# A transformer layer on eight cores: other staging buffers for the first group's values, and another order of the values in memory

**Profile.** The page is one execution under the profiler, slowest core; times in us unless marked ns, Lnnn a source line. Parts: engine busy times, 40 slices in busy tenths (PEclk is TensorE's granted clock), DMA queues, the critical chain, the costliest instruction groups (busy, mean ns, idle before and its releaser), DMA issues.

```text
span 3806.8 us, 48509 instructions; the slowest of 8 cores (3798.8 to 3806.8 us)
## 1 busy us (share of the span) xinstructions
PE 3692.4 (97%) x18304; PEld 1721.5 (45%) x18304; DVE 1314.9 (35%) x1576; ACT 1079.1 (28%) x1333; POOL 303.1 (8%) x428
## 2 busy tenths in 40 slices
PE   6799999999999999999989999999999999999998
PEld 3344444444444444444434444444444444444443
DVE  3142222321077777777781013700000000012125
ACT  2122221222077777777771001310000000000003
POOL 1000000000011111111120010100000000000000
PEclk9899999999999999999999999999999999999999
DMA  9643323333632223321226564774444343445356
GB/s 203 138 143 93 107 79 93 118 93 84 158 59 51 49 47 59 62 51 37 59 33 106 85 103 89 144 141 80 75 78 78 72 83 67 86 77 90 68 103 229
DMA packets 129298, 349.30 MB, mean 92 GB/s; under 512 B 44080, under 2 KB 68784, under 8 KB 106544
## 3 DMA queue, kind: packets, MB, share of 16 engines
q0 software_dynamic: 38016, 192.95, 29.8%
q1 hardware_dynamic: 91056, 153.25, 12.9%
HBM read 488.77 MB, written 50.33 MB: 142 GB/s over the span
## 4 chain that ended last, share of the span: by engine, by line
PE 90%; DMA 3%; ACT 3%; DVE 2%; issue 1%; another core or an unknown queue 0%; POOL 0%; ACTq 0%; DVEq 0%; SPq 0%; POOLq 0%
PE pp L547 23%; PE pp L309 11%; PE pp L463 11%; PE pp L366 11%; PE pp L296 10%; PE pp L556 9%; PE pp L432 2%; PE pp L433 2%; PE pp L407 2%; PE pp L406 2%; PE pp L280 2%; ACT pex L681 1%; DMA VDR<-kvst 1%; ACT q L657 1%; DMA yout<-oqr 1%
## 5 line engine op out<-in xcount | busy, mean ns | idle before, releaser
L547 PE MATMUL pp<-attn,slabs 128*128 128x512 bf16 x4096 | 886.9, 379 | 3.2 <-DMA slabs<-wgd 3.2
L681 ACT ACTIVATE pex<-pp,bsb 128x1024 bf16<-128x1024 f32 (+1 forms) x576 | 593.7, 1040 | 228.8 <-PE pp L407 133.7
L547 PEld LDWEIGHTS pp<-attn,slabs 128*128 128x128 bf16 x4096 | 400.6, 98 | 486.0 <-issue 5.8
L366 PE MATMUL pp<-xto,wq 128*128 128x512 bf16 x2048 | 531.7, 379 | 19.3 <-ACT q L657 19.3
L815 DVE TENSOR_TENSOR acc<-acc,pex 128x1024 f32<-128x1024 f32 x392 | 480.4, 1225 | 128.9 <-ACT pex L681 117.0
L309 PE MATMUL pp<-xnt,wk 128*128 128x512 bf16 x2048 | 452.4, 382 | 26.3 <-ACT kvst L624 26.3
L463 PE MATMUL pp<-ring,attn 128*128 128x512 bf16 x2048 | 446.4, 379 | 0.0
L556 PE MATMUL pp<-ring,x 128*128 128x512 bf16 x2048 | 442.2, 379 | 0.0
L296 PE MATMUL pp<-wv,xnt 128*128 128x512 bf16 x1792 | 400.5, 379 | 0.0
L873 DVE SCALAR_TENSOR_TENSOR x<-pp,bsb,silst 128x512 bf16<-128x512 f32 x64 | 48.0, 751 | 826.1 <-PE pp L547 826.1
L309 PEld LDWEIGHTS pp<-xnt,wk 128*128 128x128 bf16 x2048 | 200.1, 98 | 265.1 <-issue 33.0
(11 more groups left out here) (88 smaller groups left out, 2215.9 us busy)
## 6 DMA issues: line engine op xcount, KB each, us to landing
xs<-xb SPq DMA_DIRECT2D x64, 1024.0 KB, 9.8
slabs<-wgd POOLq DMA_DIRECT2D x64, 1024.0 KB, 8.3
wq<-wqd POOLq DMA_DIRECT2D x32, 1024.0 KB, 10.8
ring<-wdd POOLq DMA_DIRECT2D x64, 512.0 KB, 6.5
ring<-w3d POOLq DMA_DIRECT2D x64, 512.0 KB, 6.4
yout<-oqr SPq DMA_DIRECT2D x28, 512.0 KB, 5.8
wv<-wvd POOLq DMA_DIRECT2D x16, 512.0 KB, 28.0
wk<-wkd POOLq DMA_DIRECT2D x8, 1024.0 KB, 63.3
```

The costliest lines, as they stand in the source:

```text
L366: mm = t.matmul(pp[:, bank, :], wq[:, h, i, :], xto[:, 16 * half:16 * half + 16, 32 * i:32 * (i + 1)], start=(i == 0), stop=(i == IC - 1))
L547: mm = t.matmul(pp[:, bank, :], slabs[:, s % 8, i, :], attn[:, i, tok], start=(i == 0), stop=(i == IC - 1))
L681: s.activation(pex[:, n % 3, 0:w], src[:, 0:w], AF.Exp, bias=bsb[:, SHIFT_COL:SHIFT_COL + 1]).then_inc(s_exp, 1)
```

**Timings so far.**

| what | value |
|---|---|
| time, three runs | 3806.32, 4142.14, 4284.44 us |
| the profiled execution's own time | 3808.38 us |
| its span, slowest core (core 5) | 3806.8 us |
| spans of the eight cores | 3798.8 to 3806.8 us |
| granted clock of TensorE, mean of each core | 0.992 to 0.994 |
| TensorE busy | 3692.4 us (97%) |
| VectorE busy | 1314.9 us (35%) |
| ScalarE busy | 1079.1 us (28%) |
| DMA packets, all / under 512 B | 129298 / 44080 |

**Task.**

```
h   = layernorm(x)
q, k, v = split(h @ w_qkv.T, (4096, 1024, 1024))
a   = softmax(causal(q k^T / sqrt(128))) v          # 4 query heads share one k, v head
x   = x + layernorm(a @ w_dense.T)
u, g = split(layernorm(x) @ w12.T + b12)            # 4096 each
x   = x + layernorm((silu(u) * g) @ w3.T + b3)
```

**Patch.** The eight value parts of group 0 are copied to eight buffers `vst0` of their own, in the 8 KB that lie under the second half of the input buffer `xs` of block 5; the load of block 5 therefore waits for the eight stores. ScalarE's copies of group 0's values and of its first four key parts wait for no store. `VDR` changes from [head, group, 128, 4, 128] to [block, 128, 1024]: a store of a value part writes 128 rows of 1 KB where it wrote 512 pieces of 256 B, and a load of `vsl` reads 512 pieces of 256 B where it read 128 rows of 1 KB.

```diff
-    VDR = nc.dram_tensor("VDR", [KVH, NG, 128, 4, 128], BF16).ap()
+    VDR = nc.dram_tensor("VDR", [NBLK, 128, 1024], BF16).ap()
...
+    vst0 = sb("vst0", [128, 8, 512], BF16, 144 * KB)
...
         def evict_kv(e):
             s.wait_ge(s_acc, e + 1)
-            if e >= 4:
-                s.wait_ge(s_kvst[e % 4], 16 * (e // 4))
+            if e < 8:
+                s.activation(vst0[:, e, :], pp[:, e % 4, :], AF.Copy).then_inc(s_ev, 1)
+                return
+            if e >= 12:
+                s.wait_ge(s_kvst[e % 4], 16 * (e // 4 - 2))
             s.activation(kvst[:, e % 4, :], pp[:, e % 4, :], AF.Copy).then_inc(s_ev, 1)
...
         def store_v(b, h):
             e = ev_v(b, h)
             sy.wait_ge(s_ev, e + 1)
-            sy.dma_start(VDR[4 * h:4 * h + 4, b // 4, :, b % 4, :].rearrange("k p d -> p k d"),
-                         kvst[:, e % 4, :].rearrange("p (k d) -> p k d", k=4)).then_inc(s_kvst[e % 4], 16)
+            if e < 8:
+                sy.dma_start(VDR[b][:, 512 * h:512 * (h + 1)], vst0[:, e, :]).then_inc(s_vst0[e], 16)
+            else:
+                sy.dma_start(VDR[b][:, 512 * h:512 * (h + 1)], kvst[:, e % 4, :]).then_inc(s_kvst[e % 4], 16)
...
                 if g == 0 and h == 4:
                     store_own(4)
-                    sy.wait_ge(s_tr, 8)
+                    for e in range(8):
+                        sy.wait_ge(s_vst0[e], 16)
                     load_x(5)
...
         for e in range(4):
-            sy.wait_ge(s_kvst[e], 16 * 32)
+            sy.wait_ge(s_kvst[e], 16 * 30)
...
-                sy.dma_start(vsl[:, g, :, :], VDR[kv, g]).then_inc(s_kv[g], 16)
+                sy.dma_start(vsl[:, g, :, :],
+                             VDR[4 * g:4 * g + 4, :, 128 * kv:128 * (kv + 1)].rearrange("b p d -> p b d")).then_inc(
+                    s_kv[g], 16)
```

More of the change, by code:

```diff
@@ L255, in build @@
     s_wv, s_wk, s_wq = sems("wv_loaded", 16), sems("wk_loaded", 8), sems("wq_loaded", 4)
-    s_kvst, s_ownst = sems("kv_stored", 4), sem("own_stored")
+    s_kvst, s_ownst, s_vst0 = sems("kv_stored", 4), sem("own_stored"), sems("v0_stored", 8)
     s_xt, s_kv = sems("xto_loaded", 2), sems("kv_loaded", 8)
```

**Predicted.** The prediction took TensorE as the bound except near the kernel's start: 26.3 us of stops plus about 2 x 2.2 us of slow clock, up to 31 us, less 3 us, gave 28 us, from 3807 to 3779 us (range 3769 to 3797).

**After the run.** About level: a run takes 0.24% less time than it did.

Ratio of the times, after to before: 0.9976, with a 95% interval of 0.9965 to 0.9987. The kernel is about 9 us faster (0.0024 x 3807 = 9.1 us): 3797.4 to 3799.6 us, against 3806.3 to 3809.8 us before. In about half of all runs, before and after alike, some cores ran at a lower granted clock and the time was 4 to 19% longer; those runs are left out of every comparison here, and where one time stands for several runs it is the median of the others. The profiled execution took 3798.46 us, with a span of 3796.9 us on its slowest core, core 3.

The account below looks back on a forecast made before the run.

Parts of the forecast that it names:

- Both stops can go: TensorE from 106.7 us: its waits of 18.59 and 7.72 us behind ScalarE's copy vanish, 26.3 us.
- The four stores issue in some 9 us, so the load of block 4 starts near 98 us: SyncE's queue: four value stores issue in some 9 us instead of 33, so block 4's load, before at 121.61 us, starts earlier.
- It lands near 123 us, is normalised near 133: Block 4's load, issued near 98 us, lands near 123 and is normalised near 133; the key parts reach it near 134.
- 3 us for late data: Deducted because block 4's load shares the DMA engines with the key weights, which may each come a few microseconds late.
- two restarts at a lowered clock: Slow TensorE clock behind the two stops, granted clock down to 0.68: about 2 x 2.2 us to be gained.
- Loads of values in 256 B pieces are hidden: Value loads should cost nothing: a load landed in 2.7 us and most are issued many microseconds ahead.
- The way to a slower kernel that was named: The last groups' value loads come 5 us late in each of eight heads: 40 us lost against 28 won, 3819 us.

**Why the prediction was wrong.**

The forecast was 3779 us, a gain of 28 us; the gain was 9 us. Block 4 below is the fifth block of input tokens. TensorE transposes it within key part 4, right behind key parts 0 to 3, and can do so only when the block has been loaded and VectorE has normalised it.

- "Both stops can go": right. Before, TensorE stood still for 18.59 and 7.72 us behind ScalarE's copies, which waited for a store to free their buffer. After, key parts 0 to 3 of group 0 run from 106 to 134 us without a stop.
- "The four stores issue in some 9 us, so the load of block 4 starts near 98 us": right in direction, and the start was even 7 us earlier. They issued in 2.89 us, and the load was issued at 91.06 us.
- **"It lands near 123 us, is normalised near 133": this is the step that failed.** That is the new issue time and about 25 us, which is what the load's first half had taken in the old kernel from issue to landing (24.5 us). In the old kernel that time was short because the load went out late, 19 us before the key weights ran out. Most of the stores' pieces were still ahead of it, but 1,405 packets of SyncE's queue went through from 134 to 142 us, as the weights ended. In the new kernel the load went out with nearly all 8 MB of weights still to come, and four stores and one more, none of them landed, ahead of it in its queue. It took 47.2 us to the first half and 54.8 us to the second, and landed at 138 and 146 us; the block was normalised at 152.4 us. TensorE, at block 4's transposes from 134 us on, stopped for 18.85 us. The forecast had taken off 3 us for late data.
- With that term put right, the forecast's own sum comes out near the measured one. Stops go from 26.3 to 18.8 us, and two restarts at a lowered clock (about 4.6 us) become one (about 1.6 us: the first 8 matmuls and 8 transposes took 3.8 us where a later set takes 2.2): 7.5 + 3.0 = 10.5 us, against 9.9 us between the two profiled spans and 9.1 us by the ratio.
- "Loads of values in 256 B pieces are hidden": right. They landed in 2.9 us (2.7 before), and TensorE waited for none. The way to a slower kernel that was named, value loads that come late in each head, did not occur.

The main cause of the small gain: the load of block 4 stands in SyncE's queue behind the stores, and that queue and the key weights' queue take turns on the DMA engines piece by piece. From 106 to 134 us the two queues moved 616 and 617 packets before and 532 and 527 after, and behind a packet of SyncE's queue there came one of the weights' in 2,685 of 2,714 cases that the old trace lets one tell. A turn costs mainly the weights' piece: 527 of them took 86.2% of 16 engines for 28 us, 0.73 us each, beside 0.13 us for one of the other queue (a mean over pieces of 1 KB and 8 KB). So four stores of 128 pieces, 32 turns on each of 16 engines, cost an estimated 32 x 0.87 = 28 us, whatever they hold. By the trace they took as long: the store ahead of them landed at 99.2 us and the fourth of them at 127.4 us. With the same four stores cut to a quarter of their bytes in as many pieces nothing moved (3799.3 us, block 4 at 146.4 us). With block 4's load put ahead of the stores it landed at 118.8 us, TensorE did not stop, and the kernel took 3779.3 us, which is the time that had been forecast for the change alone. With half of the key weights held back until block 4 had landed it took 3782.1 us. Either one, the order or the traffic, had to be mended for the other 17 to 19 us.

The Trainium skill states such turns, in "DMA: Bandwidth & Descriptors", section "Queues, rings and completion order": each DMA engine goes round the queues that have work, a packet at a time. The traces agree that the queues take turns. The section puts typically some 9 to 17 descriptors in a packet; here the turns were of one piece each, by the 2,685 of 2,714 cases above and by the 616 to 617 packets, with pieces of 256 B on one side and 8 KB on the other. The run with the quarter of the bytes shows the consequence.

Each half of the change alone was enough for its gain: the new layout alone took 3798.2 us, the buffers alone 3800.6 us (with one run of six at 3814 us), the two together 3798.7 us. They mend the same wait, and then all meet block 4, which landed between 146 and 148 us in each. The two are not equal once block 4 is early: with the layout and block 4's load first but no buffers the kernel took 3804.1 us, with the buffers 3779.3 us.

What was not run: the buffers with the old layout and block 4 first. Whether the layout is needed beside the buffers stays open.

**What to carry to other kernels.**

When a change lets a load be issued earlier, do not carry its old time to landing along: count the pieces that are ahead of it in its own queue and have not landed, and price each at one piece of whatever the other queue moves at that time. Small stores are then as dear as large ones, and a load that the matrix engine will wait for belongs ahead of them, with buffers enough that the stores may be late. And after taking a wait away, look up when the next operand lands before booking the whole of it.

**What the runs showed of the hardware.**

- Two DMA queues shared the engines one packet for one packet in every stretch looked at while both were full (616 to 617, 532 to 527, 568 to 562, 269 to 272), with pieces from 256 B to 8 KB on one side. A store of 128 KB in 128 pieces took 6.2 to 6.8 us beside the weights, and the same kind of store later in the stage 2.6 us (median).
- The issue time tells little of the landing. Four stores of 512 pieces held the issuing queue for 33.1 us; four of 128 pieces held it for 2.9 us, and the last of them still took 37.1 us to land.
